# Two graph convolutions and a message-passing network: one wide segment product per tile in the convolutions

**Trace summary.** One profiled execution on the slowest core, in us unless ns is written; L12 is line 12 of the kernel. 1 busy time (PEld: TensorE's weight loads), 2 busy tenths in 40 slices (PEclk: granted clock), 3 DMA queues, 4 the chain that ended last, 5 costly groups with the idle time before them and its releaser, 6 DMA issues. The chain is left out here.

```text
span 21080.0 us, 385683 instructions
## 1 busy us (share of the span) xinstructions
PE 14646.4 (69%) x123757; PEld 11652.8 (55%) x123757; DVE 10609.5 (50%) x31138; ACT 2706.9 (13%) x4769; POOL 10572.4 (50%) x11087
## 2 busy tenths in 40 slices
PE   3878888758787885687777777775556665665554
PEld 3777777647777775455555555553444444444442
DVE  6666666646666665444454454445333333333333
ACT  0000000000000000222222222222111111111111
POOL 4554554454555554455555555554555555554443
PEclk9999999879999997788888888886665666666666
DMA  2111111111111111344444444443333333333331
GB/s 73 22 22 21 22 21 22 20 39 22 21 22 22 22 22 17 86 124 123 122 123 122 123 122 123 122 122 93 93 98 97 97 98 97 98 98 94 95 94 47
DMA packets 1873293, 1536.99 MB, mean 73 GB/s; under 512 B 1263771, under 2 KB 1491839, under 8 KB 1872015
## 3 DMA queue, kind: packets, MB, share of 16 engines
q10 hardware_dynamic: 818056, 743.04, 11.1%
q1 hardware_dynamic: 698960, 517.81, 8.9%
q0 software_dynamic: 355872, 272.18, 7.7%
HBM read 1029.12 MB, written 514.05 MB: 73 GB/s over the span
## 5 line engine op out<-in xcount | busy, mean ns | idle before, releaser
L985 POOL DMA_INDIRECT s_gt<-ta_d,s_ix x6448 | 6115.2, 948 | 5789.5 <-PE pair L1174 2273.6
L877 PE MATMUL pair<-g_part,g_Oh 128*128 128x224 bf16 x50778 | 5801.8, 269 | 1697.0 <-issue 1471.9
L877 PEld LDWEIGHTS pair<-g_part,g_Oh 128*128 128x128 bf16 x50778 | 4905.0, 101 | 2409.1 <-issue 2257.0
L772 POOL DMA_INDIRECT g_gt<-ys_d,g_ix x2015 | 1933.8, 960 | 1948.2 <-DVE g_Rp L806 1337.6
L772 POOL DMA_INDIRECT g_gt<-xs_d,g_ix x2015 | 1933.9, 960 | 1944.9 <-DVE g_Rp L806 1158.1
L689 DVE TENSOR_TENSOR s_P<-psw,dlT 128x1024 f32<-128x1024 f32 x403 | 493.4, 1224 | 3508.0 <-remote 2156.4
L818 DVE TENSOR_SCALAR g_Oh<-g_dl,iog 128x384 bf16<-128x384 f16 x5642 | 1427.5, 322 | 1495.7 <-PE pair L877 1072.4
L1184 PE MATMUL psw<-s_R,s_P 128*128 128x64 f32 x6448 | 1103.3, 318 | 1231.8 <-issue 1228.9
L1184 PEld LDWEIGHTS psw<-s_R,s_P 128*128 128x128 f32 x6448 | 1129.6, 248 | 1492.1 <-issue 1490.9
L1168 PE MATMUL pair<-s_Pt,s_Bw 128*64 128x128 bf16 x19344 | 1165.1, 259 | 1102.2 <-issue 1074.7
L1130 PE MATMUL pair<-e_w,s_hT 128*128 128x128 f32 x6448 | 1253.6, 329 | 938.7 <-issue 921.0
(11 more groups left out here) (334 smaller groups left out, 15524.3 us busy)
## 6 DMA issues: line engine op xcount, KB each, us to landing
s_dl<-dl_d SPq DMA_DIRECT2D x404, 512.0 KB
seg_d<-s_sg ACTq DMA_DIRECT2D x403, 512.0 KB
s_Bw<-tb_d ACTq DMA_DIRECT2D x3224, 48.0 KB
s_Bw<-tb_d SPq DMA_DIRECT2D x3224, 48.0 KB
s_gt<-ta_d,s_ix POOLq DMA_INDIRECT x6448
e_d<-s_rT ACTq DMA_DIRECT2D x403, 256.0 KB
s_z<-e_d ACTq DMA_DIRECT2D x403, 256.0 KB
seg_d<-s_sg ACTq DMA_DIRECT2D x403, 256.0 KB
```

The source lines that it names most:

```text
L772: eng.indirect_dma_start(out=gt[k][:, s, :], out_offset=None, in_=table[:, :], in_offset=bass.IndirectOffsetOnAxis(ap=ix[k][:, s:s + 1], a ...
L877: last = eng.matmul(near_out(k, t), Oh[k][:, g, 128 * t:128 * t + 128], part[n][:, g, :, :].rearrange("p f l -> p (f l)"), start=g == 0 an ...
L985: eng.indirect_dma_start(out=gt[k][:, s, :], out_offset=None, in_=ta_d[:, :], in_offset=bass.IndirectOffsetOnAxis(ap=ix[k][:, s:s + 1], ax ...
```

**Old kernel.**

| | before |
|---|---|
| time, median of 3 (lowest to highest) | 21235.24 us (21224.64 to 21236.33) |
| the profiled execution | 21081.75 us, span 21080.0 us |
| TensorE matmul busy | 14646.4 us (69%) |
| VectorE busy | 10609.5 us (50%) |
| GpSimd busy | 10572.4 us (50%) |
| ScalarE busy | 2706.9 us (13%) |
| granted TensorE clock, span | 0.808 |
| granted TensorE clock, 2000 to 2500 us (first loop) | 0.95 |

**Computes.**

```python
def _gcn_conv(x, row, col, edge_w, W, b, num_nodes):
    ...
    norm = dis[r] * ew * dis[c]
    xw = x @ W.T
    msg = xw[r] * norm[:, None]
    out = jax.ops.segment_sum(msg, c, num_segments=num_nodes)
    return out + b
...
h = jax.nn.relu(_gcn_conv(x, row, col, edge_w, W1, b1, num_nodes))
out = _gcn_conv(h, row, col, edge_w, W2, b2, num_nodes)
...
x = _layernorm(x + _L0_gnn_ref(x, edge_index, edge_weight, ...))
x = _layernorm(x + _L1_gnn_ref(x, edge_attr_8, src, dst, ...))
```

**Patch.** The three parts of a tile's messages lie side by side in one right-hand side of 48 columns, and one product makes three sums of 16 columns, kept apart. The eviction, the store and the scratch tensor (`seg48_d` in place of `seg16_d`) get three times the columns, and so does all that `Sums` does after the two loops; the three sums are added at the nodes, in the last part of each convolution. ScalarE makes the first and second bf16 part (two casts), VectorE the two subtractions, the second of them one step later (`L_MSG`). The segment products come one step later and stand ahead of the near products in TensorE's order. The first `node_phase` uses `seg48_d` too and keeps its sums in `spare`.

```diff
@@ -697,6 +697,7 @@
         v_p, p_seg, a_seg, a_h, p_pre, p_x, a_sq, v_ln, v_msg = [
             mark(f"e_{n}") for n in ("vp", "pseg", "aseg", "ah", "ppre", "px", "asq", "vln", "vmsg")]
         v_pt, p_rt, v_sum = [mark(f"e_{n}") for n in ("vpt", "prt", "vsum")]
+        v_msr, a_c0, v_rest, a_c1 = [mark(f"e_{n}") for n in ("vmsr", "ac0", "vrest", "ac1")]
         p_u, v_red, v_tab = [mark(f"e_{n}") for n in ("pu", "vred", "vtab")]
         p_pe, a_he, p_xe, a_sqe, v_lne, p_zt, a_zt = [
             mark(f"e_{n}") for n in ("ppe", "ahe", "pxe", "asqe", "vlne", "pzt", "azt")]
@@ -718,10 +719,10 @@
         def conv_loop(tag, table, blank=False):
 
 
-            FG, GA = 16, G - XP
-            L_GA, L_LN, L_SEG, L_ST = 3, 5, 6, 7
+            FG, FS, GA = 16, 48, G - XP
+            L_GA, L_LN, L_MSG, L_SEG, L_ST = 3, 5, 6, 7, 8
             held = ys[:, :, :]
-            seg_rows = seg16_d.rearrange("w t f -> w (t f)")
+            seg_rows = seg48_d.rearrange("w t f -> w (t f)")
             with ExitStack() as c:
                 def many(name, shape, dt=F32, n=2):
                     return [sbuf(c, f"{tag}_{name}{b}", shape, dt) for b in range(n)]
@@ -766,14 +767,14 @@
                         if stage(j, L_GA):
                             k = (b - L_GA) % 8
                             done(eng, v_ix, j, L_GA)
-                            done(eng, v_msg, j, L_GA + 8)
+                            done(eng, v_msr, j, L_GA + 8)
                             settle(eng, s_m[1])
                             for s in range(GA):
                                 eng.indirect_dma_start(out=gt[k][:, s, :], out_offset=None, in_=table[:, :],
                                                        in_offset=bass.IndirectOffsetOnAxis(ap=ix[k][:, s:s + 1], axis=0),
                                                        ).then_inc(s_g[k].sem, 16)
                     drive(eng, step, L_GA)
-                    gather_lasts(eng, seg16_d, FG)
+                    gather_lasts(eng, seg48_d, FS)
 
                 def dve(eng):
                     eng.tensor_copy(columns, iow[:, :])
@@ -795,20 +796,14 @@
                         eng.reduce_sum(gt[k8][:, GA:G, :], own[:, :, :, :], axis=AX.X)
                         eng.drain()
 
-                    def message_parts(eng, k):
-
-                        eng.tensor_copy(Rp[k][:, :, 0, :], R[k][:, :, :])
-                        eng.drain()
-                        eng.tensor_tensor(rest[:, :, :], R[k][:, :, :], Rp[k][:, :, 0, :], ALU.subtract)
-                        eng.drain()
-                        eng.tensor_copy(Rp[k][:, :, 1, :], rest[:, :, :])
-                        eng.drain()
-                        return eng.tensor_tensor(Rp[k][:, :, 2, :], rest[:, :, :], Rp[k][:, :, 1, :], ALU.subtract)
-
                     def step(j, i, b):
                         if stage(j, 0):
                             landed(eng, s_g, GA, i, b, 5)
                             eng.tensor_copy(ix[(b + 3) % 8][:, :], srcT[:, bass.ds((j + 3) * G, G)]).then_inc(v_ix.sem, 1)
+                        if stage(j, L_MSG):
+                            k = (b - L_MSG) % 2
+                            done(eng, a_c1, j, L_MSG)
+                            eng.tensor_tensor(Rp[k][:, :, 2, :], rest[:, :, :], Rp[k][:, :, 1, :], ALU.subtract).then_inc(v_msg.sem, 1)
                         if stage(j, L_PT):
                             t = b - L_PT
                             h = (t // 2) % 2
@@ -825,11 +820,11 @@
                             landed(eng, s_g, GA, i, b, L_LN)
                             eng.tensor_tensor(R[k][:, :, :], gt[k8][:, :, :],
                                               bc(ew[:, bass.ds((j - L_LN) * G, G)].rearrange("p (s o) -> p s o", o=1), [128, G, FG]),
-                                              ALU.mult)
-                            eng.drain()
-                            message_parts(eng, k).then_inc(v_msg.sem, 1)
+                                              ALU.mult).then_inc(v_msr.sem, 1)
                             onehot(eng, P[k], columns, j - L_LN).then_inc(v_p.sem, 1)
-                    drive(eng, step, L_LN)
+                            done(eng, a_c0, j, L_LN)
+                            eng.tensor_tensor(rest[:, :, :], R[k][:, :, :], Rp[k][:, :, 0, :], ALU.subtract).then_inc(v_rest.sem, 1)
+                    drive(eng, step, L_MSG)
 
                 def table_parts(eng):
 
@@ -849,16 +844,24 @@
                     warm(eng)
 
                     def step(j, i, b):
+                        if stage(j, L_LN):
+                            k = (b - L_LN) % 2
+                            done(eng, v_msr, j, L_LN)
+                            eng.activation(Rp[k][:, :, 0, :], R[k][:, :, :], ACT.Copy).then_inc(a_c0.sem, 1)
                         if stage(j, L_SEG):
                             k = (b - L_SEG) % 2
                             done(eng, p_seg, j, L_SEG)
                             landed(eng, s_so, 1, i, b, L_SEG + 2)
-                            eng.activation(sg[k][:, :], psw[:, 0:G * FG], ACT.Copy).then_inc(a_seg.sem, 1)
+                            eng.activation(sg[k][:, :], psw[:, 0:G * FS], ACT.Copy).then_inc(a_seg.sem, 1)
                         if stage(j, L_ST):
                             k = (b - L_ST) % 2
                             done(eng, a_seg, j, L_ST)
                             settle(eng, s_m[0])
-                            eng.dma_start(seg_rows[:, bass.ds((j - L_ST) * (G * FG), G * FG)], sg[k][:, :]).then_inc(s_so[k].sem, 16)
+                            eng.dma_start(seg_rows[:, bass.ds((j - L_ST) * (G * FS), G * FS)], sg[k][:, :]).then_inc(s_so[k].sem, 16)
+                        if stage(j, L_LN):
+                            k = (b - L_LN) % 2
+                            done(eng, v_rest, j, L_LN)
+                            eng.activation(Rp[k][:, :, 1, :], rest[:, :, :], ACT.Copy).then_inc(a_c1.sem, 1)
                     drive(eng, step, L_ST)
                     for k in range(2):
                         eng.wait_ge(*s_so[k](16 * turns(k, 2)))
@@ -867,6 +870,16 @@
                     eng.wait_ge(*v_tab(1))
 
                     def step(j, i, b):
+                        if stage(j, L_SEG):
+                            k = (b - L_SEG) % 2
+                            done(eng, v_p, j, L_SEG)
+                            done(eng, v_msg, j, L_SEG)
+                            done(eng, a_seg, j, L_SEG + 1)
+                            for s in range(G):
+                                t = SLOT_TILE[s]
+                                last = eng.matmul(psw[:, FS * t:FS * t + FS], P[k][:, s, :],
+                                                  Rp[k][:, s, :, :].rearrange("p n f -> p (n f)"), start=True, stop=True)
+                            last.then_inc(p_seg.sem, 1)
                         if stage(j, L_PRE):
                             k = (b - L_PRE) % 2
                             done(eng, v_pt, j, L_PRE)
@@ -879,20 +892,10 @@
                                                           start=g == 0 and n == 0 and t % 2 == 0, stop=g == GN - 1 and n == 2,
                                                           skip_group_check=True)
                             last.then_inc(p_u.sem, 1)
-                        if stage(j, L_SEG):
-                            k = (b - L_SEG) % 2
-                            done(eng, v_p, j, L_SEG)
-                            done(eng, v_msg, j, L_SEG)
-                            done(eng, a_seg, j, L_SEG + 1)
-                            for s in range(G):
-                                t = SLOT_TILE[s]
-                                for n in range(3):
-                                    last = eng.matmul(psw[:, FG * t:FG * t + FG], P[k][:, s, :], Rp[k][:, s, n, :], start=n == 0, stop=n == 2)
-                            last.then_inc(p_seg.sem, 1)
                     drive(eng, step, L_SEG)
 
                 in_block(nc, {"gpsimd": pool, "vector": dve, "scalar": act, "tensor": pe, "sync": sp})
-                for m in (v_p, p_seg, a_seg, v_pt, v_msg, p_u, v_red):
+                for m in (v_p, p_seg, a_seg, v_pt, v_msg, p_u, v_red, v_msr, a_c0, v_rest, a_c1):
                     m.passed(NIST)
                 v_ix.passed(NIST + 3)
                 v_tab.passed(1)
@@ -1373,10 +1376,10 @@
 
             with ExitStack() as c:
                 room = sbuf(c, "c1_room", [128, NT])
-                agg = sbuf(c, "agg16", [128, C, 16])
+                agg = sbuf(c, "agg48", [128, C, 48])
                 c_runs = sbuf(c, "c1_runs", [128, NT])
                 tx = ys
-                sums = Sums(c, "ns16", seg16_d, 16, agg, room, c_runs)
+                sums = Sums(c, "ns48", seg48_d, 48, agg, room, c_runs)
                 xT = [room[0:64, 256 * k:256 * k + 256] for k in range(2)]
                 hT = [room[:, 512 + 256 * k:768 + 256 * k] for k in range(2)]
                 v_tx, p_xt, a_xt, p_hid, a_hid, p_y, v_y, s_ys = [
```

(25 more changed lines are left out.)

**Predicted.** TensorE was taken to bound the kernel in the two convolution loops. From 21235 us, 800 us saved (about 1.0 us a step, between 400 and 1400 us) and 20 us added for node sums gave about 20450 us, range 19850 to 21050 us.

**Effect.** About level: a run takes 0.44% more time than it did.

The changed kernel takes 21315.2 us (median; 21131.38 to 21463.06), the kernel before 21223.12 us beside it: 1.0044 times as long, 95% interval 1.003 to 1.0057. Forecast were 20450 us and a range of 19850 to 21050 us. A ratio leaves out executions over 1.5% above the fastest of the same kernel, so it can differ from the quotient of the medians. The profiled execution of the changed kernel spans 21333.4 us, with a mean granted clock of 0.791 against 0.808.

A forecast was written before the change was run, and what follows sets the result against it.

The forecast's parts named there:

- The gaps between near products as a late supply of instructions: TensorE, convolution loops: gaps follow the burst of 48; each instruction removed worth 54 ns, 32 of them 1400 us in all.
- Saving of 0.5 us a step on the products themselves: TensorE, convolution loops: 16 of 24 segment products and their weight loads removed, 31 ns a pair, 400 us in all.
- VectorE's slack takes the round trips over ScalarE: Convolution loops: VectorE's slack of some 1.4 us a step takes two round trips over ScalarE.
- Node sums, 20 us more: Node sums with 48 columns add an estimated 20 us.
- The rival, a store that holds ScalarE's eviction: Convolution loops: store three times as large stretches the step by perhaps 0.8 us, 21900 us; chance of slower 0.09.

The follow-up runs named there:

- the wide product alone: Kernel before with 48-column segment products, larger eviction, store and node sums; VectorE's message parts, order and gather release as before: 20898.99 us, ratio 0.9602.
- late release: Changed kernel with gathers waiting again for the third message part instead of `R`: 21028.99 us, ratio 0.9668; on another chip 21165.43 us, ratio 0.9915.

**Why the prediction was wrong.**

**The measured outcome.** The change saves its work on TensorE, and TensorE gives it back in pauses. It pauses while GpSimd issues indirect gathers, waiting for no semaphore. In the kernel before, groups of five gathers stood apart and cost 2.55 us of pauses each; in the changed kernel they follow each other closely, long stretches of pauses (over 6 us) go from 15 to 181, and the clock falls to half in them. In both loops together 310 us were saved on the segment products themselves; 301 us more went to pauses and 96 us to near products, of which 6132 instead of 3792 ran at half clock. With one gather a step instead of five, all pauses together shrink from 2161 to 71 us in the kernel before, and the change gains 489 us in the loops.

**The gaps between near products as a late supply of instructions.** The prediction took them to follow from the quick burst of 48 segment products and loads, valued each instruction removed at 54 ns, and so raised the gain from the 0.5 us a step of the products themselves to 1.0 us, 800 us in all. This step failed: with 32 of 174 instructions a step gone, all pauses together grew from 2161 to 2462 us. It was read from the order of TensorE's own events in one step (burst, 21 products, gaps), and GpSimd's gathers in the same timeline were not laid beside them. The pauses begin 4.4 us after a group of gathers starts and end about 1.1 us after its last one, in the median, and behind each of the 790 groups of the kernel before after its start-up there is one; with four of five gathers taken out and all of TensorE's instructions left in, idle time on "issue" before near products was at most 17.8 us in 2000 us. The Trainium skill (Runtime: NRT & Kernel Launch, "Instruction fetch mechanics") gives TensorE room for 2048 instructions; the loop's body of 8 steps has 1392 products and loads. The trace agrees with a body that fits: no packet of an instruction queue was moved in 1000 to 4000 us or 5000 to 8000 us of the kernel before. That trace alone spoke against the step.

**Saving of 0.5 us a step on the products themselves (400 us).** Right in size, a little high: 310 us in the two loops, and with one gather a step 486 us (652 to 166 us), where the loops gain 489 us, 0.61 us a step.

**VectorE's slack takes the round trips over ScalarE.** Right: VectorE waits 26.2 us in 1000 us for the second cast, and with one gather a step TensorE idles 0.0 us.

**Node sums, 20 us more.** Right: 22 us, with the dense parts.

**The rival, a store that holds ScalarE's eviction.** Wrong as well. At 2501.97 us the store was issued that the eviction of the segment sums at 2511.49 us waits for, and its sixteen completions are recorded from 2503.38 to 2503.89 us, long before the eviction at 2511.49 us. What came last is the segment products' own semaphore: their last product started at 2506.53 us, its increment is recorded at 2511.39 us, when TensorE's pauses ended. So the wait that the profile calls "remote" was here one for TensorE, by a late increment. VectorE's product with the edge weights, `R`, waited for the same increment and started at 2511.52 us. The order of the waits suggests that this kept the old kernel regular, which no run tests by itself: `R` releases the next gathers, and so did not start before the pauses of the last ones were over. In the kernel before `R` came 0.8 us or more after the end of the last group in three quarters of the steps; in the changed one it came in a quarter of them less than 0.1 us after that end or before it.

**Which part of the change undid the regularity.** This is open. The gathers wait for `R` instead of the last message part, and start 1.08 us after it instead of 2.41 us. Put on the wide product alone, this took it to 1.0024 times the time before, where the wide product alone had 0.960; taken out of the whole change, it left 0.967 and, on another chip, 0.9915, where the whole change had 1.0044 and 1.0065. The signs agree, but the pairs come from different chips, and the same late release moved by 2.5 points from one chip to the other. The pair whose chips are alike in the time of the kernel before (1.0065 where that took 21243 us, 0.9915 where it took 21265 us) gives 1.5 points, or 1.1 by the medians of all executions; yet in its traces the groups stand as close with the late release (157 groups of ten) as without (146). The casts, the order and the early release without the wide product cost 1.5% (ratio 1.0146), by near products at half clock (7883 against 4031) and not by longer pauses. Why the clock falls more often there was not isolated.

**What to carry to other kernels.**

Idle time of an engine on "issue" is not free of other engines: before a sum counts on it, lay it over the timeline of all of them, the software-issued DMAs of GpSimd above all, and over whole loops. A signal that is given earlier starts its receiver earlier, and where two engines disturb each other a spacing that looks like slack may be what keeps them apart; look at the distribution of step times (here a median of 9.16 us before and 8.17 us after, with means of 9.60 and 9.70 us) and not at the good step. When a change takes a wait out of such a loop, measure each part by itself, on one chip.

**What the runs showed of the hardware.**

- While GpSimd issued indirect gathers (0.95 us each, 1.25 us apart), TensorE's supply sank to about one load and product in 0.70 us, from some 4.4 us after the first until about 1.1 us after the last; removing four of five gathers removed it. The semaphore increment of the last segment product was late in the same time: it was recorded 4.86 us after the product's start in the step at 2506.53 us, 4.68 us in the median of both loops of the kernel before, and 0.18 us with one gather a step. By which path GpSimd disturbs TensorE was not tried.
- TensorE's granted clock fell to half in those pauses and near products then started 0.18 us apart instead of 0.10 us (means 0.184 and 0.097 us); in the changed kernel this lasted 1978 us of 7854 us, in the kernel before 873 of 7766 us.
- A wait for such a late increment stood in the profile as "remote": the 9.46 us of ScalarE before its eviction at 2511.49 us, 0.10 us after the increment at 2511.39 us.
- The same kernel took 21772 us on one chip and 21243 and 21265 us on two others. A ratio measured on the first (0.967) was 0.9915 on the third.
